# The third output block ahead of the norm of block 8, and unread matmuls at three waits of TensorE

### Which function is being tuned?

```python
h = x @ W_in.T + b_in
s = s * decay + B_p * h[t];  y[t] = C_p * s            # scan over the tokens
a = layernorm(y @ W_out.T + b_out) * gamma + beta
x1 = layernorm(x + a)
# fake_quant: clip(round(w / (max|W| / 127))) * (max|W| / 127)
h = gelu(x1 @ fake_quant(W_fc).T + b_fc + 2 * (x1 @ A_fc.T) @ B_fc.T)
f = h @ fake_quant(W_proj).T + b_proj + 2 * (h @ A_proj.T) @ B_proj.T
return layernorm(x1 + f)
# D = 1024, FF = 4096, 2 x 8192 tokens
```

### What was edited?

`final(2)` moves ahead of `ln_stat1(8)`, `ln_gamma(8)` and `ln_add(8)` on VectorE; on GpSimd `add_beta(8)` and `rstd3(2)` move ahead of `rstd1(8)`. TensorE gets 4 matmuls of 512 columns after `fold_fc(5)`, 8 after `fold_fc(7)` and 12 between `maxima(1)` and `fold_pj(0, 0)`, without waits or signals of their own; what they write is overwritten before anything reads it.

```diff
--- before.py
+++ after.py
@@ -680,11 +680,11 @@
                 rstd3(0)
                 zb(2)
                 rstd3(1)
+                add_beta(8)
+                rstd3(2)
                 rstd1(8)
-                add_beta(8)
                 add_beta(9)
                 zb(3)
-                rstd3(2)
                 rstd3(3)
                 rstd2(8)
                 for i in range(3):
@@ -814,6 +814,16 @@
                     t.matmul(pH(h), la[:, 128 * (i % 16):128 * (i % 16) + 128],
                              lb[:, D * (i // 16) + 512 * h:D * (i // 16) + 512 * h + 512],
                              start=True, stop=True).then_inc(h_full, 1)
+
+                def spin(n):
+
+                    for _ in range(n):
+                        t.matmul(pF[:, 1024:1536], la[:, 0:128], lb[:, 0:512], start=True, stop=True)
+
+                def spin_last(n):
+
+                    for _ in range(n):
+                        t.matmul(pO[1][:, 0:512], idb[:], qdst(7)[:, 0, :], start=True, stop=True)
 
                 def fc_group(tt, pos, m):
                     q = FCORD[pos]
@@ -948,9 +958,11 @@
                 fold_fc(4)
                 trans(3)
                 fold_fc(5)
+                spin(4)
                 fold_fc(6)
                 trans(4)
                 fold_fc(7)
+                spin(8)
                 for i in range(4):
                     fold_fc(8 + i)
                     fc_group(0, 0, i)
@@ -990,6 +1002,7 @@
                 fc_group(0, 7, 2)
                 fc_group(0, 7, 3)
                 maxima(1)
+                spin_last(12)
                 fold_pj(0, 0)
                 fold_pj(0, 1)
                 for i in range(14):
@@ -1650,10 +1663,10 @@
                     fold_pj(i, 1)
                 final(0)
                 final(1)
+                final(2)
                 ln_stat1(8)
                 ln_gamma(8)
                 ln_add(8)
-                final(2)
                 final(3)
                 for i in range(3):
                     ln_stat1(9 + i)
```

### Where does the old version spend its time?

One profiled execution on the slowest core, in us unless ns is written; L12 is line 12 of the kernel. 1 busy time (PEld: TensorE's weight loads), 2 busy tenths in 40 slices (PEclk: granted clock), 3 DMA queues, 4 the chain that ended last, 5 costly groups with the idle time before them and its releaser, 6 DMA issues.

```text
span 664.8 us, 8898 instructions; the slowest of 8 cores (659.3 to 664.8 us)
## 1 busy us (share of the span) xinstructions
PE 623.4 (94%) x2918; PEld 281.4 (42%) x2918; DVE 334.0 (50%) x365; ACT 284.7 (43%) x355; POOL 193.5 (29%) x228
## 2 busy tenths in 40 slices
PE   0999999999889979999899999999999999999995
PEld 0344444444344434444344444444444444444442
DVE  0549999977899977777623222244302221000232
ACT  1348742479899569540256600036650004441000
POOL 6515443473210000403713452245400242000230
PEclk9989999999799999999899999999999999999999
DMA  8999997984679999564462202233201211000111
GB/s 111 175 298 255 241 281 222 310 260 133 211 253 311 334 290 299 165 225 133 128 221 96 96 33 95 96 113 110 95 34 44 84 64 63 1 0 1 64 64 63
DMA packets 19982, 100.85 MB, mean 152 GB/s; under 512 B 2553, under 2 KB 2809, under 8 KB 16994
## 3 DMA queue, kind: packets, MB, share of 16 engines
q1 hardware_dynamic: 18226, 90.58, 41.4%
q0 software_dynamic: 1712, 9.70, 9.1%
HBM read 89.00 MB, written 20.97 MB: 165 GB/s over the span
## 4 chain that ended last, share of the span: by engine, by line
PE 72%; DMA 13%; DVE 5%; issue 4%; ACT 3%; POOL 2%; DVEq 0%; POOLq 0%; ACTq 0%; SPq 0%
PE pO L857 29%; PE pF L836 28%; DMA wout<-woutT 6%; DMA xr<-xTt 4%; PE pF L766 3%; PE pF L731 2%; PE pF L814 2%; PE pO L766 2%; PE pF L857 2%; DMA rawp<-wpjP 2%; DMA ospill<-lnr 2%; ACT rawq L1139 2%; DVE samax L1409 1%; PE pO L803 1%; PE pF L780 1%
## 5 line engine op out<-in xcount | busy, mean ns | idle before, releaser
L836 PE MATMUL pF<-ybuf,wfc 128*128 128x512 bf16 x1024 | 229.9, 383 | 2.5 <-DVE a L1519 2.5
L857 PE MATMUL pO<-wpj,G 128*128 128x512 bf16 x960 | 219.5, 380 | 1.2 <-DVE lnr L1519 1.2
L1162 ACT ACTIVATE G<-pF,sv,sscal 128x512 bf16<-128x512 f32 x128 | 98.8, 776 | 199.6 <-PE pF L836 199.5
L836 PEld LDWEIGHTS pF<-ybuf,wfc 128*128 128x128 bf16 x1024 | 100.7, 99 | 125.4 <-issue 9.2
L857 PEld LDWEIGHTS pO<-wpj,G 128*128 128x128 bf16 x960 | 93.9, 98 | 112.6 <-issue 2.8
L1519 DVE SCALAR_TENSOR_TENSOR lnr<-pO,sscal,lnr 128x1024 f32<-128x1024 f32 x13 | 16.7, 1282 | 180.0 <-PE pO L857 180.0
L731 PE MATMUL pF<-xr,win 128*128 128x512 bf16 x320 | 73.9, 395 | 18.0 <-DMA xr<-xTt 18.0
L731 PEld LDWEIGHTS pF<-xr,win 128*128 128x128 bf16 x320 | 32.2, 101 | 59.1 <-issue 24.4
L632 POOL TENSOR_SCALAR lnr<-lnr,rs,nb 128x1024 f32<-128x1024 f32 x14 | 16.7, 1192 | 104.1 <-DMA lnr<-aspill 63.8
L622 POOL TENSOR_SCALAR veps<-mv 128x1 f32<-128x1 f32 x16 | 3.6, 223 | 147.1 <-DVE mv L1477 135.5
L1088 ACT ACTIVATE ub<-pF,cbb,cb 128x512 bf16<-128x512 f32 x40 | 30.7, 773 | 35.3 <-PE pF L731 35.3
(11 more groups left out here) (109 smaller groups left out, 544.6 us busy)
## 6 DMA issues: line engine op xcount, KB each, us to landing
rawp<-wpjP SPq DMA_DIRECT2D x9, 2048.0 KB, 13.0
rawq<-wfcQ SPq DMA_DIRECT2D x8, 2048.0 KB, 27.3
rre<-wpjP SPq DMA_DIRECT2D x16, 512.0 KB, 15.4
lnr<-xtok SPq DMA_DIRECT2D x14, 512.0 KB, 5.7
aspill<-lnr SPq DMA_DIRECT2D x14, 512.0 KB, 6.9
lnr<-aspill SPq DMA_DIRECT2D x14, 512.0 KB, 3.2
yout<-lnr SPq DMA_DIRECT2D x13, 512.0 KB, 2.6
xr<-xTt POOLq DMA_DIRECT2D x5, 1024.0 KB, 19.9
```

Source lines behind the costliest of these rows:

```text
L836: mm = t.matmul(fb(n), qdst(q)[:, k, 128 * m:128 * m + 128], ybuf[tt][:, k, :], start=(k == 0), stop=(k == NCH - 1))
L857: return t.matmul(pR(b)[:, 512 * h:512 * h + 512], G[:, gslot(m), 128 * (b % 4):128 * (b % 4) + 128], pdst(m)[:, 512 * h:512 * h + 512], s ...
L1162: s.activation(G[:, p, :], fb(n), AF.Gelu, bias=col(C_BFC, m), scale=sscal[:, 1:2]).then_inc(f_free, 1)
```

### What were the times without the change?

| | |
|---|---|
| median of 3 runs | 665.94 us (665.37 to 668.57) |
| profiled execution | 666.34 us; span 664.8 us on its slowest core (659.3 to 664.8) |
| TensorE busy | 623.4 us (94%) |
| VectorE, ScalarE, GpSimd busy | 334.0, 284.7, 193.5 us |

### What did the forecast say?

TensorE was taken to bound the kernel nearly everywhere (623.4 of 664.8 us). The terms 4.2 + 1.7 + 1.0 = 6.9 us gave 659.0 us, range 656.3 to 662.0.

### Faster or slower?

The edit saved 1.2% of the run time.

The changed kernel takes 0.9884 of the time before (95% interval 0.9855 to 0.9914), 7.7 us less on 666.13 us. Two of its four executions, 706.83 and 718.96 us, were disturbed (a granted clock of 0.91 to 0.93 on one die) and are left out, so its median of 683.36 us says nothing; the others took 658.93 and 659.88 us. Their mean, 659.4, is 6.7 us under the median of before, which lies inside the same interval.

A forecast was written before the change was run, and what follows sets the result against it.

The forecast's parts named there:

- Reading the third block earlier: Start of the second tile: moving `final(2)` saves TensorE's 2.51 us wait and 1.8 us from the clock; 4.2 us.
- 12 unread matmuls in the wait for the second scale: Second scale: the 2.96 us wait stays, the matmuls fit and hold the clock, so slow matmuls after it go; 1.7 us.
- 12 unread matmuls ahead of the first groups: First folds: matmuls fill two gaps, 2.9 us less on TensorE, but VectorE and its DMA waits pass on only 1.0 us.
- The norm of block 8 ends at about the same moment: Second tile: despite the move, this norm ends about when it did before, ahead of its transpose; no size given.
- The way to the other side: Gaps filled on other cores or old pace until 290 us: 24 matmuls add 5.2 us against 4.2; 667 us, slower 0.03.

### Why was the prediction right, and where it was not?

The main cause: the third output block is now read out of PSUM before the norm of block 8, so at the start of the second tile TensorE no longer stands 2.5 to 2.9 us for the PSUM bank that this block held, and no longer runs at the lower clock behind it, as it did on 7 of 8 cores. That stretch fell from 25.15 to 20.72 us, 4.4 of the 7.3 us that three stretches of the kernel gave; with this move alone and no extra matmuls the kernel took 0.9941 of the time before. The rest is the clock that extra matmuls, whose results nobody reads, hold at two other waits; with them alone it took 0.9967.

The prediction was 659.0 us, 6.9 us less; measured was 7.7 less, with 5.7 to 9.7 in the interval.

- **Reading the third block earlier, 4.2 us predicted, 4.43 measured.** The price was the wait in the slowest core's row, 2.51 us, plus 1.8 us more for the next 80 matmuls; as written these make 4.3. The 1.8 compares 19.11 us to the end of the last matmul with 17.3 to where the next would start; 80 such matmuls at the full clock took 17.43, so 1.7 is the like-for-like term, and 2.51 + 1.7 is the predicted 4.2. With the bank read as late as before and the wait filled with 11 unread matmuls, 1.75 us came, and 2.7 us were left, so both terms stand.
- **12 unread matmuls in the wait for the second scale, 1.7 predicted, 1.57 measured.** From the maxima to the first fold of `W_proj` it still takes 3.25 us, and the 12 matmuls fit in; the folds behind it fell from 56.34 to 54.77 us, and to the same value with the extra matmuls alone. The size is less sure than it looks: in the two profiles whose kernels left these matmuls out and changed only the second tile, the folds took 55.77 and 56.28 us, and on single cores 55.67 to 57.35.
- **12 unread matmuls ahead of the first groups, 1.0 predicted, 1.29 measured, but not by the reason given; here the agreement is luck.** The prediction read 2.9 us of slow matmuls on one core and cut them to 1.0, since VectorE and the transfers would let no more pass. VectorE let nearly all of it pass. In the 8 us behind the wait of 2.54 us that core was granted 0.62 of the clock, which makes 3.0 us lost, and it took 72.68 us to the second maxima where a core at the full clock without a late transfer took 70.10: 2.6 us. Two other cores, without late transfers, were granted 0.79 and 0.81, 1.5 to 1.7 us lost, and took 71.5: 1.4 us. On 3 of 8 cores the clock did not fall at all, so the median gain came out near the guess. The transfers did count, on some cores: one core of the kernel before took 72.44 us at the full clock with 3.9 us of waits of VectorE for raw `W_proj`. In the changed kernel four cores without such waits take 70.08 to 70.11, and the slowest core, with 3.4 us of them, 72.03, so between the slowest cores of the two profiles only 0.65 us came. The view of waits of VectorE, 165 to 242 us, of the changed kernel's core 2, which became the slowest, shows it:

```profile
DVE samax L1422 <- DMA rawp<-wpjP: 3.4, 2, 2.4
```

- **"The norm of block 8 ends at about the same moment", ahead of its transpose: a step that failed.** It ends 9.8 us after the second tile's first matmul, not 4.8. The reading placed the third block in front of the norm as if it cost only its first operation; the norm now stands behind all of it, the wait for GpSimd's root included (from 312.27 to 317.4 us), and behind a normalizing operation that takes 2.75 us instead of 0.81 while GpSimd adds beta. The 3.0 us that the cast of block 8 had in hand were used up, and TensorE reached the transpose 0.3 us late on 3 of 8 cores; that is all it cost. With the addition put back behind the root, that operation took 0.81 us again on all 8 cores, but the norm then waited for the later addition and the stretch took 21.39 us: no way to get the slack back.
- **The way to the other side, that the 24 unread matmuls come on top of the path, did not happen.** The two stretches in which they stand took 16.69 and 3.25 us with them and without.
- What stays open: how much of the 7.7 us is the earlier start of the slowest core (1.27 us between the two profiles); the runs have too few profiles to tell.

VectorE's normalizing operation took 2.75 us on all 8 cores beside GpSimd's addition of 2.35 us, and 0.81 us on all 8 without it. The Trainium skill, "Trainium Architecture — The Big Picture", section "What this means for kernel authors", has VectorE and GpSimd contend for a shared port pair under an exclusive lock; the trace agrees.

### What carries over to other kernels?

When TensorE waits for a PSUM bank, read that bank out ahead of work whose result is needed later, and then follow that work to the moment it is needed: here 4.4 us came for 3.0 us of slack and a new wait of 0.3 us on some cores. A wait of TensorE that cannot be removed can be filled with unread matmuls that fit into it; what the wait had cost beyond itself was 1.3 to 1.8 us in the median over the cores, and up to 2.6 us on one core. Before counting such a gain, look at all cores: what one core lost to the clock another lost to a late transfer, and only the slowest one sets the time.

### What did the runs show of the hardware?

The same wait of TensorE does not always bring the lower clock. Cores on which the granted clock fell from 2.4 to 1.2 GHz after a wait, out of 8. "Move alone" is the changed kernel without the extra matmuls, "extra matmuls alone" the one without the move, "third block's wait filled" the kernel before with 11 unread matmuls in that wait:

| wait | kernel | us | cores |
|---|---|---|---|
| first folds | before | 2.54 | 5 |
| first folds | move alone | 2.54 | 6 |
| first folds | third block's wait filled | 2.53 | 8 |
| second scale | before | 2.96 | 8 |
| second scale | move alone, third block's wait filled | 2.95 to 3.04 | 8, 8 |
| third block | before | 2.51 to 2.86 | 7 |
| third block | extra matmuls alone | 2.51 to 2.85 | 3 |
| first folds | half of the extra matmuls | 1.68 | 0 |
| second scale | half of the extra matmuls | 1.66 | 2 |
| first folds, second scale | after | 0.81, 0.37 | 0 |
| third block | third block's wait filled | at most 0.47 | 0 |

At the first folds the three kernels with the wait of 2.53 or 2.54 us are the same up to that point, so 5, 6 and 8 cores of 8 are the spread from one execution to the next. This was not expected: one core's trace had been read as if 2.5 us always cost the clock and 1.8 never did. In these runs a wait of 0.81 us or less never did, and one of 1.66 us did on 2 of 8 cores. The Trainium skill, "TensorE: Matmul & The Clock Gate", section "What's actually happening", says that the monitor behind the clock watches in a free-running window that doesn't reset with the kernel, so that the number of slow matmuls varies from run to run; two cores of the kernel with the extra matmuls alone, with waits of 2.84 and 2.85 us for the third block, of which one kept its clock, fit this, but no run here shows that the window is the cause.
